# Empty TensorE instructions that make every step of a recurrent attention loop 512 words long

## The edit

A helper puts a number of empty instructions into TensorE's program. There are 235 of them ahead of its first wait, and 20 in every even step and 23 in every odd one, between group 0's scores and the wait for group 1's hT. No product, wait or signal is changed.

```diff
         @block.tensor
         def _(pe):
             mm = pe.matmul
+
+            def fill(count):
+
+                for _ in range(count):
+                    pe.nop(hint="fill")
+
+            fill(235)
             pe.wait_ge(s_kw, 48)
...
                 pe.wait_ge(s_hT, ka + 1)
                 scores(0, (3, 2, 1, 0)).then_inc(s_sc, 1)
+                fill(20 if t % 2 == 0 else 23)
                 pe.wait_ge(s_hT, kb + 1)
                 scores(1, (3, 2, 1))
                 transpose_exp(ka, 0)
```

## What the kernel has to compute

```python
def attend(h):
    q = h @ Wq.T
    scores = jnp.einsum('bc,bsc->bs', q, context)
    alpha = jax.nn.softmax(scores, axis=-1)
    ctx = jnp.einsum('bs,bsc->bc', alpha, context)
    return jnp.tanh(jnp.concatenate([ctx, h], axis=-1) @ Wout.T + b_out)

def step(carry, x_t):
    h, c, attn = carry
    gates = jnp.concatenate([x_t, attn], -1) @ W_ih.T + b_ih + h @ W_hh.T + b_hh
    i, f, g, o = jnp.split(gates, 4, axis=-1)
    c = sigmoid(f) * c + sigmoid(i) * jnp.tanh(g)
    h = sigmoid(o) * jnp.tanh(c)
    attn = attend(h)
    return (h, c, attn), attn

x = x + scan(step, layernorm(x))                 # 128 steps
x = x + moe_top2(layernorm(x), 8 experts)        # gelu experts, gates of the pooled rows
```

## Where the time went without the edit

| | |
|---|---|
| median of 3 runs | 1158.39 us |
| the profiled execution | 1157.72 us, span 1155.9 us, granted clock 0.999 |
| TensorE matmul busy | 1100.6 us (95%), 31688 matmuls and as many weight loads |
| VectorE, ScalarE, GpSimd busy | 66%, 46%, 20% |
| TensorE's first instruction waits for data | 7.8 us |
| instruction queue q8 | 249 packets, 4.08 MB |
| the chain of waits, by engine | PE 75%, DVE 14%, ACT 6%, issue 4% |

### Its profile

How to read it: one execution, slowest core, us unless ns; L and a number is a source line. 1 busy time by engine, 2 the same in 40 slices (tenths; PEclk the granted TensorE clock), 3 DMA queues, 4 the chain that set the end, 5 groups by cost and what they waited for, 6 DMA issues and landing times.

```text
span 1155.9 us, 71788 instructions
## 1 busy us (share of the span) xinstructions
PE 1100.6 (95%) x31688; PEld 794.3 (69%) x31688; DVE 768.4 (66%) x3540; ACT 532.2 (46%) x1933; POOL 235.0 (20%) x584
## 2 busy tenths in 40 slices
PE   5999999999999999999999999999999999989998
PEld 2677777777777777777777777777777777754443
DVE  3566666666666666666666666656666666669998
ACT  1344444444444444444444444444444444449887
POOL 1001111111011111110111111111111111029997
PEclk9999999999999999999999999999999999999999
DMA  6111111111111111111111111111111111101222
GB/s 236 56 49 45 50 46 47 45 50 46 47 46 49 43 51 45 50 43 50 45 45 48 45 49 50 43 45 44 51 48 45 50 48 45 31 24 55 74 74 73
DMA packets 80601, 61.52 MB, mean 53 GB/s; under 512 B 9249, under 2 KB 75042, under 8 KB 79778
## 3 DMA queue, kind: packets, MB, share of 16 engines
q1 hardware_dynamic: 79712, 55.49, 15.7%
q10 hardware_dynamic: 578, 1.44, 0.4%
HBM read 35.92 MB, written 20.97 MB: 49 GB/s over the span
## 4 chain that ended last, share of the span: by engine, by line
PE 75%; DVE 14%; ACT 6%; issue 4%; DMA 1%; SPq 0%; POOL 0%; DVEq 0%
PE bank L883 16%; PE bank L858 14%; PE bank L960 9%; PE bank L876 7%; PE bank L778 7%; PE bank L839 7%; PE bank L846 4%; ACT tg L457 3%; DVE aw L620 3%; ACT tc L470 3%; DVE terms L612 3%; PE bank L892 3%; DVE hT L627 2%; DVE h L624 2%; DVE tg L615 2%
## 5 line engine op out<-in xcount | busy, mean ns | idle before, releaser
L858 PE MATMUL bank<-keys,hT 128*8 128x154 f32 (+3 forms) x8192 | 336.1, 295 | 17.2 <-DVE hT L627 12.6
L883 PE MATMUL bank<-vals,aw 128*8 128x128 f32 (+3 forms) x8192 | 297.7, 273 | 1.5 <-issue 1.2
L858 PEld LDWEIGHTS bank<-keys,hT 128*8 128x8 f32 (+3 forms) x8192 | 186.9, 89 | 107.5 <-DVE hT L627 69.4
L883 PEld LDWEIGHTS bank<-vals,aw 128*8 128x8 f32 (+3 forms) x8192 | 201.8, 89 | 5.8 <-issue 4.0
L450 ACT ACTIVATE expo<-masked,neg_max 128x154 f32<-128x154 f32 x256 | 108.8, 425 | 199.8 <-DVE neg_max L607 199.8
L612 DVE SCALAR_TENSOR_TENSOR terms<-tg 128x64 f32<-128x64 f32 x256 | 57.6, 225 | 135.2 <-ACT tg L457 135.0
L474 ACT COPY vs<-bank 128x128 f32<-128x128 f32 x256 | 67.9, 265 | 152.8 <-PE bank L883 152.8
L631 DVE TENSOR_REDUCE den<-expo 128x1 f32<-128x154 f32 x256 | 79.0, 308 | 63.0 <-ACT expo L450 63.0
L381 POOL TENSOR_TENSOR zsum<-zsum,z 128x128 f32<-128x128 f32 x63 | 28.7, 455 | 421.1 <-DVE z L657 421.1
L876 PE MATMUL bank<-tails,aw 128*8 128x128 f32 x2048 | 104.0, 274 | 10.6 <-DVE aw L620 0.2
L960 PE MATMUL bank<-zT,ew 128*128 128x512 f32 (+2 forms) x260 | 113.5, 588 | 0.4 <-DVE acc L735 0.2
(11 more groups left out here) (103 smaller groups left out, 1728.2 us busy)
## 6 DMA issues: line engine op xcount, KB each, us to landing
x_gate_rows<-x_rows SPq DMA_DIRECT2D x128, 128.0 KB, 2.0
x_gates<-x_gate_rows SPq DMA_DIRECT2D x256, 64.0 KB, 2.1
ctx_attn<-in_ctx_dup SPq DMA_DIRECT2D x4, 1024.0 KB, 13.2
xb<-in_x_tbd SPq DMA_DIRECT2D x64, 64.0 KB, 2.9
xo<-in_x_tbd SPq DMA_DIRECT2D x16, 256.0 KB, 2.7
out<-res SPq DMA_DIRECT2D x16, 256.0 KB, 2.0
xa<-in_x_tbd SPq DMA_DIRECT2D x63, 64.0 KB, 2.8
wf<-in_w_gates ACTq DMA_DIRECT2D x1, 832.0 KB, 10.7
```

What stands on the lines that cost most here:

```text
L858: last = mm(ps_row[g][rows_of(j, width), :], pair_of(hT[g], j * NP + i, i), keys[:, g * J * NP + j * NP + i, :], start=(i == NP - 1), stop ...
L883: last = mm(ps_val[g][rows_of(j, width), :], pair_of(aw[g], j * NP + i, i), vals[:, g * J * NP + j * NP + i, :], start=False, stop=(i == 0 ...
```

## Forecast, written ahead of the run

The prediction took TensorE, working 95% of the span, to bound the 128 steps. From 1158.4 us it took 10.9 for the irregular losses, less a little that stays, giving 1148 us, range 1145 to 1160.

## Measured

The edit cost 4.6% of the run time.

The kernel after takes 1213.3 us (median of 4 runs, 1212.15 to 1213.74) against 1159.5 us in the same comparison: a ratio of 1.0465, with a 95% interval of 1.0449 to 1.0481. It is 54 us slower; 1148 us was forecast.

A forecast was written before the change was run, and what follows sets the result against it.

The forecast's parts named there:

- the irregular losses: In the 128 steps: two steps average 15.41 us, undisturbed 15.23, bad 16.17; bad ones return about every 92 us.
- Pinning them: Fixing where instruction blocks begin, around the first scores, was to remove 0.17 us in two steps, 10.9 us over 64 pairs.
- an undisturbed pair of before: Two steps of the loop without the irregular loss, read from GpSimd's additions to zsum: 15.23 us.
- the 0.41 us for which the weight loads stand: Gap before the wait for group 1's hT, claimed to hold 23 empty words at 14 ns, 0.32 us.
- the first wait of 7.8 us: At the start, TensorE's wait for its first data, claimed to hold the 235 empty words.
- The strongest way to slower: Empty words take twice as long, 0.64 us, 0.23 us beyond the gap in 128 steps: about 1177 us; slower had chance 0.16.

## Looking back

### Why the prediction was wrong

The main cause of the 54 us: an empty instruction (an empty word) occupies TensorE's sequencer, which works through its program in order, for 71 ns, and 20 to 23 of them at the wait for group 1's hT outlast that wait, by 0.31 us in an even step and by 0.68 in an odd one. With five small products, which make 20 words, in their place (and three empty ones in odd steps) the kernel took 1154.45 us in place of 1213.3, and the gap before group 1's scores was as before the change.

- *TensorE bounds the steps, and the irregular losses come from the place at which blocks of instructions begin.* Right as to the losses; that TensorE bounds the steps no run tested by itself. The fetch of a block, which before began at any place in a step, began after the change at the same two places in nearly every step (0.1 to 0.8 and 4.2 to 4.7 us after group 0's first scores, by the packets of the instruction queue), and the intervals of two steps became even. In steps 4 to 122 of the kernel before, 27 times a weight load came over 150 ns later behind the one ahead of it than at the same place of other steps (the median), 10.5 us in all; with TensorE's recorded instructions counted off in blocks of 256, all 27 stand at the same two neighbouring words of a block, and after the change there is no such load. With small products as filling and the blocks moved some 40 words earlier, a single run took 1203.5 us in place of 1154.45; TensorE stood for "issue" between h's output product and the transposition of the values 67 times, 33.1 us in all. The Trainium skill (Runtime: NRT & Kernel Launch, Instruction fetch mechanics) has instructions fetched in blocks of 256 and calls the crossing into the next one "mostly hidden". The trace after the change agrees with the size (261 packets of 16 KB for 66838 recorded instructions, 256 each); by the same runs the crossing is hidden at the first scores and is not at the transposition of the values.
- *Pinning them removes 0.17 us in two steps, 10.9 us.* The direction was right, the size partly. With the loss at the wait set aside, a pair of steps after the change takes as long as an undisturbed pair of before (16.22 us less the 0.99 lost between the two groups' scores is 15.23). With small products in place of the empty words a pair took 15.30 us on average, against 15.41 before: about 7 us over 64 pairs, of which the later start took 3.4 back. About a dozen late loads of over 150 ns, some 3 us in all, are left in that run's loop, all but one at the same two words of a block; no run tried to move them.
- *20 or 23 empty words go out at 14 ns each, 0.32 us, and fit into the 0.41 us for which the weight loads stand.* This is the step that failed. The 14 ns are right for the words of a load or a matmul, and were carried over to a word that is neither. In the trace after the change an empty word takes 71 ns, 23 of them 1.70 us. The room was misjudged too, the other way: 0.41 us is the gap between loads, but the sequencer runs ahead of them. In one odd step of that trace the first empty word stood at 639.18 us and the last load of group 0's scores ended at 639.78. The sequencer had some 1.0 us to spare (1.70 less 0.68, about), so by this estimate a dozen empty words would have been free, and not 23. The Trainium skill (Advanced Engine Details and Errata, Sequencer Loop) has the sequencer push engine instructions into a queue and execute control instructions itself. With this much the trace agrees, an empty word taken as a control instruction: the empty words ran while loads already queued went on. The same list lets other engine instructions be read and queued meanwhile; of that the trace shows nothing, as group 1's first load came only 39 ns after the start of the last of the 23.
- *The 235 words at the start fit in the first wait of 7.8 us.* Wrong for the same reason: the last of them started at 18.07 us, and the first product came at 18.25. The later wait for the context hid the most; 2.8 us stayed (group 0's first scores at 46.66 us in place of 43.88).
- *The strongest way to slower: an empty word takes twice as long, and the time is about 1177 us.* The right mechanism, with too low a price: it was five times. At the measured prices the sum is 64 x 0.99 = 63.4 us for the waits, less 10.9 for the evened blocks, plus 2.8 for the start: 55.3 us, against 53.8 measured. With the words kept and only those at the start left out it took 1212.4 us, so the place of the blocks is not what made the kernel slower. With four empty words of an even step and eight of an odd one exchanged for small products it took 1167.6 us, and between the two groups' scores only 0.03 and 0.23 us were lost.

### What to carry to other kernels

A price per instruction holds for the kind of instruction from which it was read: before adding empty ones, put a few into one run and read how far apart their records start (71 ns here, though each record is 13 ns long). The room for them is the idle time of the sequencer, which here ran ahead of its engine: some 1.0 us by the estimate above, and not the 0.41 us between the engine's own instructions. Where a long unrolled program shows gaps for "issue" that drift through its steps, look at the number of words in a step; filling it with short real instructions, at a wait, was what kept the gain here (0.5%). Where the blocks then begin has to be tried as well: the same filling with the blocks some 40 words earlier took 1203.5 us.

### What the runs showed of the hardware that was not expected

- On TensorE an empty instruction took 71 ns from its start to the next one's, a word of a float32 load or matmul 14 ns.
- The beginning of a block of 256 instructions can cost over 0.4 us a step (52 us from the first scores to the last, 1025.4 against 972.9 us in two runs with small products as filling, whose blocks begin some 40 words apart) when it falls between h's output product and the transposition of the values, and almost nothing when it falls at group 0's first scores. How costly other places are was not mapped.
- Ten two-column matmuls with their loads took 0.27 us at a wait and did not lengthen the step.
